# Attention's first stacks, queries and keys made inside the second LoRA stage, and LoRA products in four row blocks

## The chip, the cores and the metric

The kernel runs on one core of a Trainium2 chip. Its time is the device time of one execution in microseconds (us), as the median of several runs. The engines are TensorE (PE, with its weight loads as PEld), VectorE (DVE), ScalarE (ACT), GpSimd (POOL) and SyncE (SP), which here only issues DMAs.

## The reference, cut to what matters

A network of two layers works on 8 sequences of 256 tokens of width 128. Every stage takes a layer norm of the residual stream and adds its result to it. The order is: a state-space scan, a LoRA mixture (first time), a long convolution, the LoRA mixture (second time, same weights), a rotary attention with 16 heads of width 8, an attention over the batch, an expert mixture, a masked attention, and the last two again. The two stages that the change touches compute:

```
# LoRA mixture, x: (8, 256, 128) after the norm; 8 experts of rank 4
top1  = argmax(x @ gate.T + gate_b)             # one expert per token
down  = x @ lora_A[e].T                         # rank 4, of all experts: 32 rows
inter = relu(x @ wi.T + wi_b + down[top1] @ lora_B[top1].T)     # width 512
x     = residual + inter @ wo.T + wo_b
# rotary attention
q, k, v = x @ w_qkv.T                           # q and k turned by position
out     = softmax(q k / sqrt(8)) v @ w_out.T + b_out
```

## The kernel before

Tokens lie in 16 tiles of 128, four tiles (512 tokens, two sequences) to a group, so there are four groups. PSUM has 8 banks of 512 columns. Each stage is one block: every engine has its own list of instructions, written out in order, and semaphores tie them together; a stage starts on all engines when the one before it has ended on all. `attention` and `lora_ffn` are called one after the other by `network`.

**LoRA stage** (`lora_ffn`, run as f1 and f2). VectorE normalises the groups (L332), TensorE turns them (L341) and ScalarE copies them to `x_norm_t` (L348). The gate products (L844) put the four groups into four blocks of 32 PSUM rows: one bank gets the logits, one the 32 down rows of each group. VectorE picks each token's expert (L907 to L947, L913) and multiplies the down rows by that choice (L920), so `lora_down_t` holds the four groups' down rows in its four blocks of 32 rows. Then come four rounds, one per group: for each of the four blocks of the hidden width an up-product (`up`, L821) and a LoRA product (`lora`, L827) into the same bank. The LoRA product uses all 128 rows of `lora_down_t` against a weight tile that is zero outside the group's 32 rows. ScalarE applies the ReLU into `f_h` (L897). After each round TensorE multiplies the previous group by the second weights (`second`, L836); VectorE adds that to the residual (L925) and takes the statistics (L273 to L281), and GpSimd takes the power -1/2 (L288; the last group's at the next stage's start, L324). GpSimd also adds the output bias to the residual early in the stage (L814). Weights are loaded long before; SP loads the convolution's tile during f1 and does nothing in f2.

**Attention** (`attention`, run as at1 with rotary turns, later as at2 with a mask). For a sequence ("batch" b) TensorE makes q and k, each as two products (L1195) in bank 7; for b = 0 and 1 VectorE multiplies them by the turns (L1460) and splits them into three bf16 parts (L1471, L1475, L1479) with two additions on GpSimd (L1620, L1624). For b from 2 on ScalarE evacuates (L1505) and GpSimd does the rest (`split_parts`). SP stores the parts to DRAM (`puts`, L1304 and L1306) and loads them into one of three stacks (`gets`, L1317, L1319). GpSimd clears the stacks (L1608, L1609) and the value tile (L1627) first. Scores are made twice: once for the row maxima (`sq`, L1229, in four steps per batch of two units each, a unit being four products; VectorE takes the maximum, L1416), which SP copies into the stack (`maxima`, L1326), and once transposed for the exponentials (`st`, L1256). SP's order is written out: puts and gets of batches 0, 1 and 2, then maxima of batch 0, and so on.

Of the kernel before, what the change touches and what calls it, by code (L numbers as in the profile page):

```python
# [6 lines left out]
ALU = mybir.AluOpType  # L7
ACT = mybir.ActivationFunctionType
# [770 lines left out]
def lora_ffn(nc, m, name, prefetch=None):  # L779

    w = m.w
    with ExitStack() as own:
# [5 lines left out]
        down_t = sb("lora_down_t", [P, BANK])  # L788
        logits = sb("logits", [P, TILES, EXP])
# [5 lines left out]
        k = sems(nc, own, "lp xn xtp xt order g lc dc lt st hot ht dt hp h o x stats power", f"{name}_")  # L795
        ps = m.ps
        DOWN, LOG, LOG_TOK, HOT = 0, 1, 2, 3
        hidden_banks = (4, 5, 6, 7, 2, 3)
        HB_N = len(hidden_banks)

        with nc.Block() as block:
            if prefetch:
                @block.sync
                def _(sp):
                    prefetch(sp)

            @block.gpsimd
            def _(pool):
# [6 lines left out]
                                        .to_broadcast([P, TILES, DIM]), ALU.add).then_inc(k["order"], 1)  # L815
                for g in range(GROUPS - 1):
                    group_power(nc, pool, m, g, k["stats"], k["power"])

            def up(g, f):
                bank = hidden_banks[(g * FT + f) % HB_N]  # L820
                nc.tensor.matmul(ps[:, bank, :], w.wi[:, f * P:(f + 1) * P], m.xt[:, 2 * g:2 * g + 2, PAD:],  # L821
                                 start=True, stop=False, skip_group_check=True)

            def lora(g, f):
                bank = hidden_banks[(g * FT + f) % HB_N]
# [16 lines left out]
            def _(pe):  # L842
# [38 lines left out]
                second(pe, GROUPS - 1)  # L881

            @block.scalar
            def _(act):
# [6 lines left out]
                for g in range(GROUPS):  # L891
                    for f in range(FT):
                        n = g * FT + f
                        act.wait_ge(k["hp"], n + 1)
                        if g >= 2 and f == 0:
                            act.wait_ge(k["o"], g - 1)
                        nc.scalar.activation(h[:, g % 2, f, :], ps[:, hidden_banks[n % HB_N], :], ACT.Relu,  # L897
                                             bias=w.wi_b[:, f:f + 1]).then_inc(k["h"], 1)

            @block.vector  # L900
            def _(dve):
                for g in range(GROUPS):
                    normed_group(nc, dve, m, g, k["lp"], k["xn"])
                dve.wait_ge(k["lt"], 1)
# [17 lines left out]
                for g in range(GROUPS):  # L922
# [3 lines left out]
                    residual_stats(nc, dve, m, g, k["stats"], k["x"], g + 1)  # L926

# [180 lines left out]
def attention(nc, m, name, dram, a, rope):  # L1108
# [38 lines left out]
    with ExitStack() as own:  # L1147
# [147 lines left out]

        with nc.Block() as block:
            @block.sync
            def _(sp):
                def puts(b):
                    if b >= 2:  # L1300
                        sp.wait_ge(got[(b - 2) % STACKS], GOT * ((b - 2) // STACKS + 1))
                    for ready in (k["p0"], k["p1"], k["p2"]):
                        sp.wait_ge(ready, b + 1)
                    sp.dma_start(q_dram[b % 2].rearrange("c d h t -> (d h) c t"), parts[:, b % 2, 0]).then_inc(put[b % 2], 16)  # L1304
                    for c in range(PARTS):
                        sp.dma_start(k_dram[b % 2, :, c].rearrange("a d h t -> (d h) a t"), parts[:, b % 2, 1])\  # L1306
                            .then_inc(put[b % 2], 16)

                def gets(b):
                    r, part = b % STACKS, PARTS * HD  # L1310
# [1194 lines left out]
```

## Time and profile before

| | |
|---|---|
| median of 3 runs | 1204.62 us (1202.57 to 1207.83) |
| the profiled execution | 1206.05 us, its span 1204.7 us |
| TensorE (PE) busy | 922.8 us, 77% |
| VectorE (DVE) busy | 760.4 us, 63% |
| GpSimd (POOL) busy | 531.7 us, 44% |
| ScalarE (ACT) busy | 517.9 us, 43% |
| mean granted TensorE clock | 0.900 |

The span is the time from the first to the last instruction; the execution's own time includes what lies around it. Busy shares are means over stages with different limits. A granted clock of 1.00 is 2.4 GHz, 0.50 is 1.2 GHz. In a timeline row the columns are the start, the time to the last end, the engine, the line, the operation, output and inputs with their shapes, the number of instructions merged, and in brackets the idle time before and what ended it. A float32 product shows as two records.

### The profile page before, as it was taken

What the parts mean: (1) busy time and instruction counts of PE and PEld (TensorE: products, weight loads), DVE (VectorE), ACT (ScalarE), POOL (GpSimd) and SP (SyncE); (2) the same over time, 40 slices, a digit from 0 to 9 for tenths busy, and PEclk for the clock granted to TensorE, in tenths of its full rate; (3) what the DMA queues carried; (4) which work ended last, traced back from release to release, by engine and by line L of the source; (5) the groups of instructions that cost most, each with busy time, mean ns of one, the idle gap of its engine ahead of it and who ended that gap; (6) DMA issues with size and microseconds to landing.
All of it is one profiled execution on the core that took longest, in us unless ns stands there. A gap on an engine that the chain in (4) does not pass through costs nothing. (4 is left out here: it accounts for less than half of the span.)

```text
span 1204.7 us, 17818 instructions
## 1 busy us (share of the span) xinstructions
PE 922.8 (77%) x5990; PEld 569.0 (47%) x5990; DVE 760.4 (63%) x1632; ACT 517.9 (43%) x1006; POOL 531.7 (44%) x419
## 2 busy tenths in 40 slices
PE   3789898778982985788887948953688897884993
PEld 1234243233661463454543638832455564453981
DVE  5799999983247146777747773354666663776334
ACT  1787868322222311455565731221144445672220
POOL 3599999881134027536002026747131200212672
PEclk9898998898996986899998988985799999897897
DMA  6532423008200006242403011113523410001122
GB/s 227 185 116 70 142 67 136 26 1 220 59 2 1 1 1 159 75 123 70 105 2 140 2 36 43 50 46 90 134 68 84 118 42 2 0 2 42 41 49 77
DMA packets 69952, 86.02 MB, mean 71 GB/s; under 512 B 5696, under 2 KB 57896, under 8 KB 67176
## 3 DMA queue, kind: packets, MB, share of 16 engines
q1 hardware_dynamic: 66920, 78.84, 22.2%
q0 software_dynamic: 2944, 6.04, 1.9%
q8 instruction: 51, 0.84, 0.3%
q14 instruction: 37, 0.30, 0.1%
HBM read 65.30 MB, written 19.14 MB: 70 GB/s over the span
## 5 line engine op out<-in xcount | busy, mean ns | idle before, releaser
L1416 DVE TENSOR_REDUCE at_max<-psum 128x4 f32<-128x1024 f32 (+1 forms) x128 | 147.0, 1161 | 104.5 <-PE psum L1229 104.5
L1521 ACT ACTIVATE at_e<-psum 128x1024 f32<-128x1024 f32 (+1 forms) x128 | 122.7, 959 | 111.5 <-PE psum L1256 110.8
L456 POOL TENSOR_TENSOR h_state<-h_state,c_rows 128x1024 f32<-128x1024 f32 x64 | 152.3, 2401 | 13.2 <-DVE h_state L539 12.7
L288 POOL TENSOR_TENSOR ln_rstd<-ln_var_eps,minus_half 128x4 f32<-128x4 f32 x37 | 39.0, 1055 | 256.9 <-DVE ln_var_eps L281 256.9
L539 DVE TENSOR_TENSOR_SCAN h_state<-psum,h_state 128x1024 f32<-128x1024 f32 x64 | 144.4, 2282 | 2.0 <-ACT psum L734 0.5
L598 PE MATMUL psum<-h_state,ident 128*128 128x512 f32 x256 | 124.4, 616 | 1.6 <-POOL h_state L456 1.5
L734 ACT ACTIVATE psum<-delta,pack_early 128x510 f32<-128x510 f32 x128 | 82.4, 679 | 51.2 <-DVE h_state L539 51.0
L1229 PE MATMUL psum<-at_k_stack,at_q_stack 96*128 96x256 bf16 (+1 forms) x512 | 85.0, 285 | 4.4 <-DMA at_k_stack<-at_k_parts 4.4
L1256 PE MATMUL psum<-at_q_stack,at_k_stack 128*128 128x256 bf16 (+1 forms) x512 | 81.7, 272 | 8.1 <-DVE at_max L1416 7.0
L2169 ACT ACTIVATE ex_h_t<-psum 128x512 f32<-128x512 f32 x46 | 27.5, 597 | 127.6 <-PE psum L2086 127.6
L1270 PE MATMUL psum<-at_e,at_v 128*32 128x256 f32 (+1 forms) x1024 | 79.0, 383 | 0.4 <-ACT at_v L1536 0.3
L598 PEld LDWEIGHTS psum<-h_state,ident 128*128 128x128 f32 x256 | 49.0, 198 | 61.2 <-issue 52.6
L341 PE MATMUL psum<-ident,x_norm 128*128 128x128 f32 x112 | 25.2, 378 | 61.5 <-DVE x_norm L332 61.5
L2086 PE MATMUL psum<-ex_x_tile_t,ex_w_tile 128*128 128x128 f32 x368 | 70.4, 315 | 0.0
L2352 POOL DMA_INDIRECT ex_x_sorted<-token_rows,ex_source x46 | 48.0, 1044 | 41.9 <-DVE ex_source L2252 28.5
L2086 PEld LDWEIGHTS psum<-ex_x_tile_t,ex_w_tile 128*128 128x128 f32 x368 | 59.2, 202 | 2.5
L2363 POOL DMA_INDIRECT by_token<-ex_o,ex_home x46 | 46.5, 1010 | 31.3 <-DVE ex_o L2303 23.4
L1229 PEld LDWEIGHTS psum<-at_k_stack,at_q_stack 96*128 96x128 bf16 x512 | 47.6, 104 | 19.5 <-issue 11.3
L1256 PEld LDWEIGHTS psum<-at_q_stack,at_k_stack 128*128 128x128 bf16 x512 | 48.5, 100 | 17.0 <-DVE at_max L1416 9.0
L348 ACT ACTIVATE x_norm_t<-psum 128x512 f32<-128x512 f32 x28 | 16.6, 597 | 88.7 <-PE psum L341 88.7
L535 DVE TENSOR_TENSOR h_state<-psum,x_norm 128x1024 f32<-128x1024 f32 x44 | 53.0, 1203 | 2.4 <-PE psum L592 1.8
L341 PEld LDWEIGHTS psum<-ident,x_norm 128*128 128x128 f32 x112 | 18.5, 193 | 75.5 <-DVE x_norm L332 69.1
(310 smaller groups left out, 2076.2 us busy)
## 6 DMA issues: line engine op xcount, KB each, us to landing
c_rows<-bc_rows_scratch SPq DMA_DIRECT2D x32, 512.0 KB, 4.5
at_k_parts<-at_qk_parts SPq DMA_DIRECT2D x48, 192.0 KB, 6.7
at_q_stack<-at_q_parts SPq DMA_DIRECT2D x48, 192.0 KB
at_k_stack<-at_k_parts SPq DMA_DIRECT2D x16, 576.0 KB
toeplitz<-kernel_scratch SPq DMA_DIRECT2D x8, 1024.0 KB, 11.1
b_rows<-bc_rows_scratch SPq DMA_DIRECT2D x20, 256.0 KB, 4.9
e_w<-in_m_w_dram SPq DMA_DIRECT2D x2, 2048.0 KB, 10.0
at_q_parts<-at_qk_parts SPq DMA_DIRECT2D x16, 192.0 KB, 4.1
```

What stands on the lines that cost most here:

```text
L456: nc.gpsimd.tensor_tensor(h, h, cs[:, n:n + 1, :].to_broadcast([P, CH, BANK]), ALU.mult)\
L535: nc.vector.tensor_tensor(h.rearrange("p (c t) -> p c t", c=CH), b_row, du[:, q % 2], ALU.mult)\
L539: nc.vector.tensor_tensor_scan(h, decay_banks(unit).rearrange("p c t -> p (c t)"), h, 0.0, ALU.mult, ALU.add).then_inc(s["ss_h"], 1)
L598: ins = nc.tensor.matmul(ps[:, ACCUMULATED + c, :], m.ident[:], hs[:, unit % SLOTS, c * BANK:(c + 1) * BANK], start=False, stop=False, ski ...
L734: nc.scalar.activation(decay_banks(unit)[:, c, :].rearrange("p (b t) -> p b t", b=QB)[:, :, 1:], delta[:, q % 2, c, :].rearrange("p (b t) ...
L1229: ins = nc.tensor.matmul(bank[:, g, 0:key_end[i]], q_stack[0:MAXROW, r, h, i * P:(i + 1) * P], k_stack[0:MAXROW, r, h, 0:key_end[i]], star ...
L1256: ins = nc.tensor.matmul(bank[:, g, lo:], k_stack[:, r, h, i * P:(i + 1) * P], q_stack[:, r, h, lo:], start=(g == 0 and not MASKED), stop= ...
L1270: ins = nc.tensor.matmul(ps[32 * g:32 * g + 32, OB, region + lo:region + SEQ], v[:, b % 2, i, first:first + 32], e[:, s % 2, i, g, lo:], s ...
L1416: nc.vector.tensor_reduce(mx[:, i, GS * j:GS * j + GS], slot_heads(("sq", s, i))[:, :, 0:key_end[i]], AX.X, ALU.max).then_inc(k["mx"], 1)
L1521: nc.scalar.activation(e[:, s % 2, i, :, lo:], slot_heads(unit)[:, :, lo:], ACT.Exp, scale=SCALE).then_inc(k["ex"], 1)
L2086: ins = nc.tensor.matmul(bank, w1[:, i % 2, f * P:(f + 1) * P], xt[:, i % 2, :], start=False, stop=True, skip_group_check=True)
L2352: nc.gpsimd.indirect_dma_start(xs[:, i % AHEAD, :], None, e.rows, bass.IndirectOffsetOnAxis(ap=source[:, i:i + 1], axis=0))\
```

## The change

The call of the second LoRA stage moves into `attention`, behind the allocation of the first attention's tiles and semaphores, and gets an object `ahead` with pieces of the attention. Inside f2, GpSimd clears all stacks and the value tile after its bias add. In the round of group 2 TensorE turns attention's group 0 and makes q of batch 0; in the round of group 3 it makes k of batch 0, and q and k of batch 1. ScalarE copies the turned group, VectorE normalises groups 0 and 1, evacuates both batches and makes the parts of batch 0 with GpSimd, and SP stores and loads batch 0's parts. The attention's own block then starts with groups 2 and 3, the parts of batch 1 and the projections of batch 2. Bank 7 is no longer among f2's later hidden banks, as the projections use it.

In both LoRA stages the down rows of each group are repeated in all four blocks of 32 rows (a product with four identities side by side, then a copy by ScalarE). LoRA product f of a round then uses block f alone, and the four products of a round follow each other after the round's four up-products. The second attention (at2) keeps its order. The helpers `sp_puts`, `sp_gets`, `dve_evacuate`, `dve_parts`, `clear_stack`, `clear_values` and `pool_parts` hold the instructions that stood in the block before.

```diff
-def lora_ffn(nc, m, name, prefetch=None):
+def lora_ffn(nc, m, name, prefetch=None, ahead=None):
...
+        four_times = sb("four_times", [P, FT, ER])
+        down_rows = sb("lora_down_rows", [P, GROUPS, BANK])
...
-        hidden_banks = (4, 5, 6, 7, 2, 3)
-        HB_N = len(hidden_banks)
+        rotated = (2, 3, 4, 5, 6) if ahead else (2, 3, 4, 5, 6, 7)
+        hidden_banks = [4, 5, 6, 7] + [rotated[n % len(rotated)] for n in range(FT * (GROUPS - 1))]
+
+        def used_until(n):
+            return max((i + 1 for i in range(n) if hidden_banks[i] == hidden_banks[n]), default=0)
...
+            if ahead:
+                @block.sync
+                def _(sp):
+                    ahead.sp_first(sp)
...
+                if ahead:
+                    ahead.pool_clear(pool)
                 for g in range(GROUPS - 1):
                     group_power(nc, pool, m, g, k["stats"], k["power"])
+                    if ahead and g == 1:
+                        ahead.pool_parts(pool, 0)
...
+            def repeat_down(g):
+                rows = slice(g * ER, (g + 1) * ER)
+                nc.tensor.matmul(ps[:, g, :], four_times[rows].rearrange("p f r -> p (f r)"), down_t[rows, :],
+                                 start=True, stop=True, skip_group_check=True).then_inc(k["rp"], 1)
+
             def lora(g, f):
-                bank = hidden_banks[(g * FT + f) % HB_N]
-
-                nc.tensor.matmul(ps[:, bank, :], w.lora_b[:, g, f * P:(f + 1) * P], down_t[:], start=False, stop=True,
-                                 skip_group_check=True).then_inc(k["hp"], 1)
+                bank, rows = hidden_banks[g * FT + f], slice(f * ER, (f + 1) * ER)
+                nc.tensor.matmul(ps[:, bank, :], w.lora_b[rows, f, f * P:(f + 1) * P], down_rows[rows, g, :], start=False,
+                                 stop=True, skip_group_check=True).then_inc(k["hp"], 1)
...
+                pe.wait_ge(k["sel"], 1)
                 pe.wait_ge(k["dt"], 1)
                 for g in range(GROUPS):
+                    repeat_down(g)
+                for g in range(GROUPS):
+                    if g == 1:
+                        pe.wait_ge(k["dr"], GROUPS)
                     for f in range(FT):
                         n = g * FT + f
                         if g:
-                            if n >= HB_N:
-                                pe.wait_ge(k["h"], n - HB_N + 1)
+                            if used_until(n):
+                                pe.wait_ge(k["h"], used_until(n))
                             up(g, f)
+                        if ahead and g == 3 and f == 1:
+                            ahead.pe_k(pe, 0)
+                    pe.wait_ge(k["dr"], GROUPS if g else 1)
+                    for f in range(FT):
                         lora(g, f)
+                    if ahead and g == 2:
+                        pe.wait_ge(k["h"], FT)
+                        ahead.pe_turn(pe)
+                    if ahead and g == 3:
+                        pe.wait_ge(ahead.evacuated_k, 1)
+                        ahead.pe_q(pe, 1)
                     if g:
                         second(pe, g - 1)
+                    if ahead and g == 2:
+                        ahead.pe_q(pe, 0)
+                    if ahead and g == 3:
+                        ahead.pe_k(pe, 1)
                 second(pe, GROUPS - 1)
...
+                    act.wait_ge(k["rp"], g + 1)
+                    nc.scalar.activation(down_rows[:, g, :], ps[:, g, :], ACT.Copy).then_inc(k["dr"], 1)
...
+                    if ahead and g == 2:
+                        ahead.act_copy(act)
...
+                for g in range(GROUPS):
+                    rows = slice(g * ER, (g + 1) * ER)
+                    ins = nc.vector.tensor_copy(four_times[rows], m.ident[rows, rows].rearrange("p (a r) -> p a r", a=1)
+                                                .to_broadcast([ER, FT, ER]))
+                ins.then_inc(k["sel"], 1)
...
+                    if ahead and g < 2:
+                        dve.wait_ge(k["power"], g + 1)
+                        ahead.dve_norm(dve, g)
+                    if ahead and g == 1:
+                        ahead.dve_evacuate(dve, 0)
+                        ahead.dve_parts(dve, 0)
+                    if ahead and g == 2:
+                        ahead.dve_evacuate(dve, 1)
...
-def attention(nc, m, name, dram, a, rope):
+def attention(nc, m, name, dram, a, rope, first=None):
...
+        def pool_clear(pool):
+            for r in range(STACKS):
+                clear_stack(r)
+            nc.gpsimd.memset(zero[:], 0.0).then_inc(k["zero"], 1)
+            clear_values(pool)
+
+        def sp_first(sp):
+            sp_puts(sp, 0)
+            sp_gets(sp, 0)
+
+        def pe_first_turn(pe):
+            turn_group(nc, pe, m, 0, MISC, k["xn"], k["xtp"])
+
+        def pe_first_q(pe, b):
+            pe.wait_ge(k["xt"], 1)
+            pe_q(pe, b)
+
+        if first:
+            ahead = Net()
+            ahead.sp_first, ahead.pool_clear, ahead.pool_parts = sp_first, pool_clear, pool_parts
+            ahead.pe_turn, ahead.pe_q, ahead.pe_k, ahead.evacuated_k = pe_first_turn, pe_first_q, pe_k, k["ke"]
+            ahead.act_copy = lambda act: copy_group(nc, act, m, 0, MISC, k["xtp"], k["xt"])
+            ahead.dve_norm = lambda dve, g: normed_group(nc, dve, m, g, k["lp"], k["xn"])
+            ahead.dve_evacuate, ahead.dve_parts = dve_evacuate, dve_parts
+            first(ahead)
...
-                puts(0)
-                gets(0)
+                if not first:
+                    puts(0)
+                    gets(0)
...
-                turn_group(nc, pe, m, 0, 0, k["xn"], k["xtp"])
+                if not first:
+                    turn_group(nc, pe, m, 0, 0, k["xn"], k["xtp"])
                 turn_group(nc, pe, m, 1, 1, k["xn"], k["xtp"])
-                pe.wait_ge(k["xt"], 1)
-                pe_q(pe, 0)
-                pe_k(pe, 0)
+                if not first:
+                    pe.wait_ge(k["xt"], 1)
+                    pe_q(pe, 0)
+                    pe_k(pe, 0)
                 turn_group(nc, pe, m, 2, 2, k["xn"], k["xtp"])
                 turn_group(nc, pe, m, 3, 3, k["xn"], k["xtp"])
-                for b in (1, 2):
+                for b in (2,) if first else (1, 2):
...
+                for g in range(2 if first else 0, GROUPS):
                     normed_group(nc, dve, m, g, k["lp"], k["xn"])
+                if first:
+                    dve_parts(dve, 1)
+                else:
+                    for b in range(2):
+                        dve_evacuate(dve, b)
+                        dve_parts(dve, b)
...
-                for g in range(GROUPS):
+                for g in range(1 if first else 0, GROUPS):
...
+                if first:
+                    pool_parts(pool, 1)
+                else:
+                    pool.wait_ge(k["xn"], GROUPS)
+                    clear_stack(0)
+                    nc.gpsimd.memset(zero[:], 0.0).then_inc(k["zero"], 1)
+                    for b in range(2):
+                        pool_parts(pool, b)
+                        clear_stack(b + 1)
+                    clear_values(pool)
...
-        lora_ffn(nc, m, "f2")
-
-        attention(nc, m, "at1", dram, m.w.a1, True)
+        attention(nc, m, "at1", dram, m.w.a1, True, first=lambda ahead: lora_ffn(nc, m, "f2", ahead=ahead))
```

## Rows read from the trace of the kernel before

**Rows 1.** Busy time by stage: window, length, engines' busy us (instructions), clock, DMA
```profile
401.00:442.20 41.20, 38.59 (x184) 24.95 (x184) 8.71 (x44) 10.99 (x16) 3.03 (x3) 1.00 0.00 0
442.20:467.60 25.40, 14.17 (x40) 9.36 (x40) 13.21 (x26) 3.59 (x6) 19.38 (x15) 0.62 0.37 96
```

**Rows 2.** Timeline of TensorE, the first attention's start
```profile
443.41 0.66 PE L341 MATMUL psum<-ident,x_norm 128*128 128x128 f32 x4 [3.81 <-DVE x_norm L332]
...
461.23 2.07 PE L1195 MATMUL psum<-x_norm_t,pack_late 128*128 128x256 f32 x4 [0.69 <-ACT at_raw L1505]
467.66 2.72 PE L1229 MATMUL psum<-at_k_stack,at_q_stack 96*128 96x256 bf16 x12 [4.36 <-DMA at_k_stack<-at_k_parts]
...
480.56 2.40 PE L1229 MATMUL psum<-at_k_stack,at_q_stack 96*128 96x256 bf16 x12
...
489.05 1.04 PE L1256 MATMUL psum<-at_q_stack,at_k_stack 128*128 128x256 bf16 x4 [0.98 <-DMA at_q_stack<-at_max_rows]
```

**Rows 3.** Timeline of SP's DMA issues, the first attention's start
```profile
455.05 0.37 SPq L1304 DMA_DIRECT2D at_q_parts<-at_qk_parts  x1
...
459.19 1.13 SPq L1317 DMA_DIRECT2D at_q_stack<-at_q_parts  x3
...
463.00 0.39 SPq L1304 DMA_DIRECT2D at_q_parts<-at_qk_parts  x1
...
469.57 1.12 SPq L1317 DMA_DIRECT2D at_q_stack<-at_q_parts  x3
...
482.13 7.40 SPq L1326 DMA_DIRECT2D at_q_stack<-at_max_rows  x6
```

**Rows 4.** Timeline of TensorE, the rounds of both LoRA stages
```profile
291.72 3.70 PE L827 MATMUL psum<-f_lora_down_t,pack_late 128*128 128x512 f32 x8 [0.78 <-DVE f_lora_down_t L920]
...
401.01 3.70 PE L827 MATMUL psum<-f_lora_down_t,pack_late 128*128 128x512 f32 x8 [0.78 <-DVE f_lora_down_t L920]
...
411.41 3.73 PE L836 MATMUL psum<-pack_late,f_h 128*128 128x128 f32 x32
...
432.29 7.31 PE L836 MATMUL psum<-pack_late,f_h 128*128 128x128 f32 x64
```

**Rows 5.** Timeline of TensorE, last gate products of the first LoRA stage
```profile
282.42 2.66 PE L844 MATMUL psum<-x_norm_t,pack_late 128*32 128x512 f32 x12
```

**Rows 6.** Timeline of ScalarE, the second LoRA stage
```profile
393.54 0.60 ACT L888 ACTIVATE f_logits_t<-psum 128x512 f32<-128x512 f32 x1 [1.14 <-PE psum L844]
...
402.17 0.69 ACT L897 ACTIVATE f_h<-psum,pack_late 128x512 f32<-128x512 f32 x1 [7.18 <-PE psum L827]
```

**Rows 7.** Timeline of VectorE, the second LoRA stage and the attention's start
```profile
396.75 0.48 DVE L907 TENSOR_TENSOR f_logits<-psum,pack_rows_late 128x32 f32<-128x32 f32 x4 [8.67 <-PE psum L861]
...
415.25 0.69 DVE L925 TENSOR_TENSOR x_res<-x_res,psum 128x512 f32<-128x512 f32 x1 [14.30 <-PE psum L836]
...
417.37 0.16 DVE L281 TENSOR_SCALAR ln_var_eps<-ln_mean_var 128x4 f32<-128x4 f32 x1
...
442.24 4.19 DVE L332 TENSOR_SCALAR x_norm<-x_res,ln_mean_var,ln_rstd 128x128 f32<-128x128 f32 x16 [0.32 <-PEq L801]
...
450.56 1.79 DVE L1471 TENSOR_TENSOR at_qk_parts<-at_raw 128x512 bf16<-128x512 f32 x1
```

**Rows 8.** Timeline of GpSimd, the second LoRA stage and the attention's start
```profile
417.61 1.02 POOL L288 TENSOR_TENSOR ln_rstd<-ln_var_eps,minus_half 128x4 f32<-128x4 f32 x1 [24.92 <-DVE ln_var_eps L281]
...
446.49 1.80 POOL L1608 MEMSET at_q_stack<- 128x2048 f32 x1 [3.26 <-DVE x_norm L332]
```

**Rows 9.** Timeline of TensorE after two idle stretches; busy time of windows after them
```profile
796.12 2.62 PE L2154 MATMUL psum<-x_norm,ident 128*128 128x512 f32 x3 [3.09 <-DMA x_norm<-by_token]
1183.58 1.98 PE L2154 MATMUL psum<-x_norm,ident 128*128 128x512 f32 x4 [2.70 <-DMA x_norm<-by_token]
...
796.60:799.80 3.20, 3.20 (x5) 1.31 (x4) 1.67 (x11) 0.00 (x0) 0.14 (x1) 0.50 0.37 109
1184.00:1192.00 8.00, 3.54 (x8) 1.03 (x6) 6.95 (x41) 0.00 (x0) 2.42 (x3) 1.00 0.32 92
```

More of the change, by code:

```diff
@@ L903, in _ @@
                     normed_group(nc, dve, m, g, k["lp"], k["xn"])
+                for g in range(GROUPS):
+                    rows = slice(g * ER, (g + 1) * ER)
+                    ins = nc.vector.tensor_copy(four_times[rows], m.ident[rows, rows].rearrange("p (a r) -> p a r", a=1)
+                                                .to_broadcast([ER, FT, ER]))
+                ins.then_inc(k["sel"], 1)
                 dve.wait_ge(k["lt"], 1)
@@ L1294, in pe_out, with sp_puts @@
             ins.then_inc(k["out"], 1)
+        def sp_puts(sp, b):
+            if b >= 2:
+                sp.wait_ge(got[(b - 2) % STACKS], GOT * ((b - 2) // STACKS + 1))
+            for ready in (k["p0"], k["p1"], k["p2"]):
+                sp.wait_ge(ready, b + 1)
+            sp.dma_start(q_dram[b % 2].rearrange("c d h t -> (d h) c t"), parts[:, b % 2, 0]).then_inc(put[b % 2], 16)
+            for c in range(PARTS):
+                sp.dma_start(k_dram[b % 2, :, c].rearrange("a d h t -> (d h) a t"), parts[:, b % 2, 1])\
+                    .then_inc(put[b % 2], 16)
@@ new lines, in sp_gets @@
+        def sp_gets(sp, b):
+            r, part = b % STACKS, PARTS * HD
+            sp.wait_ge(put[b % 2], PUT * (b // 2 + 1))
+            if b < STACKS:
+                sp.wait_ge(k["clear"], 2 * (r + 1))
+            else:
+                sp.wait_ge(k["st"], KT * JS * (b - STACKS + 1))
+            for c in range(PARTS):
+                sp.dma_start(q_stack[c * part:(c + 1) * part, r, :, :].rearrange("p h t -> p (h t)"),
+                             q_dram[b % 2].rearrange("c d h t -> (c d) (h t)")).then_inc(got[r], 16)
+            sp.dma_start(k_stack[0:STACK, r, :, :].rearrange("p h t -> p (h t)"),
+                         k_dram[b % 2].rearrange("a c d h t -> (a c d) (h t)")).then_inc(got[r], 16)
@@ new lines, in dve_evacuate @@
+        def dve_evacuate(dve, b):
+            for n, (done, evacuated) in enumerate(((k["qp"], k["qe"]), (k["kp"], k["ke"]))):
+                dve.wait_ge(done, b + 1)
+                if rope:
+                    nc.vector.tensor_tensor(raw[:, b, n, :], misc, a.turns, ALU.mult).then_inc(evacuated, 1)
+                else:
+                    shift = a.bq[:, 0:1] if n == 0 else 0.0
+                    ins = nc.vector.tensor_scalar(parts[:, b, n, 0, :], misc[:, 0:SEQ], shift, None, ALU.add)
+                    if n:
+                        ins.then_inc(k["p0"], 1)
+                    nc.vector.tensor_scalar(qk[:, b, n, :], misc[:, 0:SEQ], shift, None, ALU.add)\
+                        .then_inc(evacuated, 1)
@@ new lines, in dve_parts @@
+        def dve_parts(dve, b):
+            dve.wait_ge(k["qe"], b + 1)
+            dve.wait_ge(k["ke"], b + 1)
+            if rope:
+                nc.vector.tensor_tensor(parts[:, b, :, 0, :], raw[:, b, :, 0:SEQ], raw[:, b, :, SEQ:], ALU.add)\
+                    .then_inc(k["p0"], 1)
+                dve.wait_ge(k["full"], b + 1)
+            dve.wait_ge(k["p0"], b + 1)
+            nc.vector.tensor_tensor(parts[:, b, :, 1, :], qk[:, 0 if rope else b], parts[:, b, :, 0, :], ALU.subtract)\
+                .then_inc(k["p1"], 1)
+            dve.wait_ge(k["p1"], b + 1)
+            dve.wait_ge(k["rest"], b + 1)
+            nc.vector.tensor_tensor(parts[:, b, :, 2, :], qk_rest[:], parts[:, b, :, 1, :], ALU.subtract)\
+                .then_inc(k["p2"], 1)
@@ new lines, in pool_parts @@
+        def pool_parts(pool, b):
+            pool.wait_ge(k["ke"], b + 1)
+            if b:
+                pool.wait_ge(k["p2"], b)
+            if rope:
+                nc.gpsimd.tensor_tensor(qk[:, 0], raw[:, b, :, 0:SEQ], raw[:, b, :, SEQ:], ALU.add)\
+                    .then_inc(k["full"], 1)
+                pool.wait_ge(k["full"], b + 1)
+            pool.wait_ge(k["p0"], b + 1)
+            nc.gpsimd.tensor_tensor(qk_rest[:], qk[:, 0 if rope else b], parts[:, b, :, 0, :], ALU.subtract)\
+                .then_inc(k["rest"], 1)
@@ L1299, in puts @@
                 def puts(b):
[L1300 to L1307, printed above, removed]
[L1309 to L1320 removed]
+                    sp_puts(sp, b)
+                def gets(b):
+                    sp_gets(sp, b)
                 def maxima(b, half):
```

78 lines of the change are left out of this document (15 added, 63 removed).

## Prediction

> **What bounds the kernel now.** I read the page first for shares: TensorE 77%, VectorE 63%, the rest under half, so nothing is full and only single stages can be worth something. The chain of waits on the page describes the last expert stage and says nothing of this change, so I went on to the busy table by stage. In [rows 1] the second LoRA stage after its routing (401.0 to 442.2) has TensorE busy for 38.6 of 41.2 us with VectorE under 9 and GpSimd at 3; the first attention's start (442.2 to 467.6) has TensorE at 14.2 of 25.4, GpSimd at 19.4 and a granted clock of 0.62. The first is bound by TensorE, the second by a chain. The timelines then name that chain. In [rows 2] the turning transposes start at 443.41, 1.2 us after VectorE's first normalisation [rows 7], and the first score product starts at 467.66, released by the load of the first key stack. In between lie two batches' projections, their parts on VectorE and GpSimd, and the trip through DRAM: parts ready and stored at 455.05, loads issued at 459.19 [rows 3]. The start, from 442.24 to 467.66, costs 25.4 us.
>
> **Part 1: LoRA products in row blocks, both stages.** Before, each of the four rounds of a stage issues four LoRA products of 512 columns, eight records in 3.70 us [rows 4]: 3.43 us plus a tail of 0.27, so 0.86 us a product. Every product uses all 128 rows, of which 96 hold zeros. After, four products of a round lie in four blocks of 32 rows and write four banks. No row of the trace shows blocks of rows beside one another. The nearest is the gate line: six products of 512 columns in four blocks of 32 columns take 2.66 us [rows 5], where six one after another would be 5.1. So a round is worth between 0.86 (all four at once) and 3.43 (one after another), or with the 0.27 tail uncovered 4 x 1.13 = 4.5. I take 0.95, near the gate row.
>
> The Trainium skill (TensorE: Matmul & The Clock Gate, Part 3) puts four row tiles with 512 columns at 3.07 times the speed of one after another. By that a round is 1.12 and the gain below is 1.0 us smaller; no row here shows it for blocks of rows.
>
> Something new lies ahead of the first round. Once the masked down-projection is ready, four repeat products run (first result at 1.13), ScalarE copies each (0.60 for 128x512, [rows 6]), and only then comes LoRA round 0: copies done at about 1.13 + 4 x 0.60 = 3.6, round 0 finished at 2.8. TensorE's next group starts at 3.6 where it started at 3.43: +0.2. The other three rounds save 3 x (3.43 - 0.95) = 7.4. Each stage: **-7.2**. The ReLUs now come four at a time, 4 x 0.69 = 2.8 us [rows 6], under a second product of 3.6 (half of the 7.31 in [rows 4]), so hidden. Four small VectorE copies for the selector fall into an 8.67 us idle stretch [rows 7]; uncovered they would cost under 1 us. The first LoRA stage has no added work besides: its -7.2 goes straight to the end, since the next stage starts from its last statistics.
>
> **Part 2: what is put into the second LoRA stage.** GpSimd's clearing (six memsets at 1.80 [rows 8], the value tile and small ones: some 13 us) lands after its bias add, in its 24.92 us of idle before 417.61 [rows 8]: free, with VectorE's routing beside it; bounds 0 to 1.1 (what VectorE lost once beside GpSimd, part 3). On TensorE the added work is in order, so it costs in full:
> - a turn of four transposes, 0.6 ([rows 2], without its tail), after a wait for VectorE. From the end of a second product VectorE takes 2.3 for add and statistics (415.25 to 417.53, [rows 7]), GpSimd's power 1.0 [rows 8], four normalisations 1.1, handoffs 0.3: 4.7; TensorE has 3.43 + 0.95 to do meanwhile. Wait 0.3.
> - q and k of two batches, 4 x 0.86 = 3.4.
> - k of batch 0 needs q evacuated by VectorE, which is queued behind add, statistics, power and normalisation of group 1: 4.7 + 0.69 = 5.4 after the second product; TensorE has q and two up-products, 2.6. Wait **2.9**, with two up-products, the LoRA round and a second product queued behind it.
> - k of batch 1 needs q's evacuation, queued behind VectorE's third add and statistics: 2.3 + 0.69 + 0.2 = 3.2, and TensorE has nothing between. Wait **3.2**, with the last second product behind it.
>
> Sum 10.4. Two stops of about 3 us may also lower the clock: after 3.09 us of idle the granted clock was 0.50 (1.2 GHz), after 2.70 it stayed at 1.00 [rows 9]. If it drops at both, some 3.4 us of work each runs at half speed, 1.7 lost each; bounds 0 to 5, I take 2. The second stage: -7.2 + 10.4 + 2 = **+5.2**. SP stores and loads batch 0's parts meanwhile; it has nothing else queued there.
>
> **Part 3: what the attention's start becomes.** From VectorE's first normalisation: groups 2 and 3 take 8 x 0.26 = 2.1 [rows 7]; GpSimd's add for batch 1 begins in the middle, and the row in which VectorE worked beside that add shows 1.79 where like operations take 0.69 [rows 7], so +1.1 (bounds 0 to 1.3). Then the last turn 0.7 [rows 2], q of batch 2 at 2.07 and its evacuation 0.7, k at 2.07 and its evacuation 0.7 (half-clock rows [rows 2], the nearest, as TensorE stays mostly idle; at full clock 1.0 less each). With handoffs 9.6 instead of 25.4: **-15.8**. Batch 0's stack landed long before. Late next is batch 1's stack: parts at 7.7, store to load 4.1 to 6.6, load to use 8.5 [rows 3], so 20.3 to 22.7; it is wanted 13.7 us after the first score (the second of the three units in the 480.56 row, [rows 2]), at 23.3. It just fits.
>
> GpSimd then starts batch 2's parts at once instead of after the memsets, so SP passes its stores and loads about 1 us earlier against the scores, and the row maxima queued behind them (482.13, [rows 3]) too; TensorE waited 0.98 for those [rows 2]: **-1.0**.
>
> **Sum:** -7.2 + 5.2 - 15.8 - 1.0 = -18.8, from the profiled execution's 1206.05 (span 1204.7 and 1.35 around it) 1187.3. That execution lies 1.4 above the median of 1204.62; from the median it is 1185.8. I forecast **1186**. With the bounds above (no clock drop, no GpSimd contention, full clock in the start, rounds of 0.86) it falls to 1180; with 5 us of clock, two tails of 0.27 per round for 4.3 us, and a late stack, it rises to 1195.
>
> **Rivals.**
> 1. *Row blocks don't overlap.* Nothing but the column row speaks against it. Then the repeats take 3.43, round 0 another 3.43, and the group after starts at 6.9 instead of 3.43; the other rounds save nothing: +3.4 per stage. With 10.1 inserted (the turn no longer waits), 2 of clock and the start's -16.8: 6.8 + 10.1 + 2 - 16.8 = +2.1, **1207** from the median: no change.
> 2. *Each block product pays its own tail* (slower). If changing the block empties the array, a product costs 1.13: repeats and round 0 take 9.0 instead of 3.43, three rounds 4.5 instead of 3.43, +8.9 per stage; 17.8 + 10.1 + 2 - 16.8 = +13.1, **1218**. With s us per product the change is 40s - 32: it decides against the kernel from s = 0.8 and is visibly slower from 0.95. Against it: the column blocks show no tail each. The Trainium skill (TensorEngine Tiling, Key Properties) says that a change of tiling mode drains the engine, which speaks for some such price.
> 3. *The inserted work costs more*: TensorE stays at half clock from the first stop to the stage's end. Two k, one q, two up-products, a LoRA round and two second products are 12.4 us at full clock and as much again at half, of which 2 are in the sum: +10, **1196**, still faster. For it: VectorE's queue stands behind both stops.
>
> **Chances.** Forecast 0.70 (own range 1180 to 1195), rival 1 0.13, rival 2 0.07, rival 3 0.10. Differences under 0.5% (6 us) can't be told from none here: faster (below 1198.6) 0.78, same 0.14, slower 0.08. Range 1177 to 1202: forecast and rival 3, nearly all; left out are rivals 1 and 2.
>
> **What would show it.** Row blocks: the records of a round's LoRA products start within 0.1 us of each other, and a round from up-products to up-products is 7.9 us, not 10.44 (half of 411.41 to 432.29, [rows 4]). Inserted work: TensorE waits of about 3 us ahead of both k projections, released by VectorE; a stage end 3 to 7 us later against the first LoRA product. Start: first score under 10 us after the first normalisation, released by ScalarE's evacuation and not by a load. Wrong would be LoRA records 0.43 us apart, a score step that waits for the second stack, or a first score over 15 us in.

## The result: 0.6% faster, where 1.5% was forecast

After the change the median of 12 runs is 1203.59 us (1194.64 to 1210.75), beside 1207.63 us of the kernel before in 12 runs on the same chip: a ratio of 0.9944, 95% interval 0.992 to 0.9967. The forecast was 1186 us in a range of 1177 to 1202; the kernel became faster, but by about 7 us by that ratio (4 between the two medians), and it lies outside the range. The profiled execution took 1201.1 us. Two lines of its page, the span and the busy shares:

```profile
span 1199.8 us, 17876 instructions
PE 909.7 (76%) x6006; PEld 562.5 (47%) x6006; DVE 781.4 (65%) x1640; ACT 519.5 (43%) x1014; POOL 530.4 (44%) x419
```

TensorE lost 13 us of work, and VectorE gained 21, though it was given little to do. The table sets the stretches of the two profiled executions against the steps of the prediction. Each is read from the timeline, from the first row of one kind to the first (or the end) of the next; a stage's "first normalisation" is VectorE's first row of L332 in it.

| stretch (us) | before | after | change | predicted |
|---|---|---|---|---|
| f1, first product with the chosen down rows to the end of the last second product | 38.6 | 31.9 | -6.7 | -7.2 |
| f2, first normalisation to first such product | 17.1 | 23.7 | **+6.6** | 0 |
| f2, that product to the end of the last second product | 38.6 | 46.0 | +7.4 | +5.2 |
| attention, first normalisation to first score | 25.4 | 9.4 | -16.0 | -15.8 |
| first score to first transposed score | 21.4 | 21.2 | -0.2 | -1.0 |
| from there to the next stage's first normalisation | 148.0 | 145.8 | -2.2 | 0 |
| f1's first normalisation to the end of the span | 930.2 | 920.3 | -9.9 | -18.8 |

(What the last line holds beyond the others is +1.2 spread over stretches that nothing touches.) Ahead of f1's first normalisation, in a stage that no kernel here changes, the mark itself lies at 274.5 us before, at 279.5 after and between 275.4 and 281.6 in the eight experiments, so single spans carry a noise of some us, and the stretches are the better evidence.

The timeline of TensorE after the change, some rows of f1, of f2 and of the attention (in brackets the idle time before and what ended it):

```profile
296.76 1.14 PE L839 MATMUL psum<-f_lora_down_t,f_four_times 32*128 32x512 f32 x8 [0.87 <-DVE f_lora_down_t L966]
...
303.63 1.14 PE L844 MATMUL psum<-f_lora_down_rows,pack_late 32*128 32x512 f32 x8
...
308.38 3.60 PE L834 MATMUL psum<-x_norm_t,pack_late 128*128 128x512 f32 x8
...
404.18 1.11 PE L884 MATMUL psum<-ident,f_hot_wide 128*128 128x128 f32 x4 [7.36 <-DVE f_hot_wide L959]
406.16 2.09 PE L839 MATMUL psum<-f_lora_down_t,f_four_times 32*128 32x512 f32 x8 [0.87 <-DVE f_lora_down_t L966]
408.89 2.09 PE L844 MATMUL psum<-f_lora_down_rows,pack_late 32*128 32x512 f32 x8 [0.64 <-ACT f_lora_down_rows L929]
410.91 4.37 PE L834 MATMUL psum<-x_norm_t,pack_late 128*128 128x512 f32 x8
...
434.32 1.13 PE L1249 MATMUL psum<-x_norm_t,pack_late 128*128 128x256 f32 x4 [2.63 <-DVE at_raw L1377]
...
445.84 1.54 PE L1249 MATMUL psum<-x_norm_t,pack_late 128*128 128x256 f32 x4 [2.97 <-DVE at_raw L1377]
447.17 5.01 PE L853 MATMUL psum<-pack_late,f_h 128*128 128x128 f32 x32
...
464.24 2.74 PE L1283 MATMUL psum<-at_k_stack,at_q_stack 96*128 96x256 bf16 x12 [0.69 <-ACT at_raw L1627]
...
485.42 1.03 PE L1310 MATMUL psum<-at_q_stack,at_k_stack 128*128 128x256 bf16 x4 [1.63 <-DMA at_q_stack<-at_max_rows]
```

Four products in row blocks take 1.14 us together, where the eight records of [rows 4] took 3.70. The two stops ahead of k (2.63 and 2.97) are there, and the first score waits for ScalarE and not, as in [rows 2], for a load. What was not foreseen is the row at 404.18: TensorE stands still for 7.36 us ahead of the choice transposes, and the rows behind it take about twice what f1's take. The wait is ended by VectorE's `hot_wide`, so the next view is VectorE's timeline, in f1 and in f2:

```profile
283.59 5.23 DVE L947 COPY f_four_times<-ident 32x128 f32<-32x128 f32 x4
...
294.54 0.63 DVE L959 COPY f_hot_wide<-f_hot 128x128 f32<-128x128 f32 x4
...
386.56 11.90 DVE L947 COPY f_four_times<-ident 32x128 f32<-32x128 f32 x4
398.49 0.48 DVE L953 TENSOR_TENSOR f_logits<-psum,pack_rows_late 128x32 f32<-128x32 f32 x4
...
399.98 0.29 DVE L999 TENSOR_REDUCE f_best<-f_hot 128x16 f32<-128x128 f32 x1
400.30 0.29 DVE L1001 TENSOR_TENSOR f_hot<-f_hot,f_best 128x128 f32<-128x128 f32 x1
400.62 3.50 DVE L959 COPY f_hot_wide<-f_hot 128x128 f32<-128x128 f32 x4
```

and GpSimd's timeline of the same stretch of f2:

```profile
386.73 4.51 POOL L823 TENSOR_TENSOR x_res<-x_res,pack_rows_late 128x2048 f32<-128x2048 f32 x1 [3.12 <-DVE x_norm L332]
391.19 1.80 POOL L1402 MEMSET at_q_stack<- 128x2048 f32 x1
...
400.15 1.80 POOL L1403 MEMSET at_k_stack<- 128x2048 f32 x1
...
401.96 2.02 POOL L1406 MEMSET at_v<- 128x2176 f32 x1
```

In f2 of the kernel before, VectorE's widening copies and TensorE's choice transposes behind them read:

```profile
398.89 0.63 DVE L913 COPY f_hot_wide<-f_hot 128x128 f32<-128x128 f32 x4
...
399.57 0.66 PE L867 MATMUL psum<-ident,f_hot_wide 128*128 128x128 f32 x4 [1.14 <-DVE f_hot_wide L913]
```

Beside GpSimd's clears four widening copies take 3.50 us instead of 0.63, and four selector copies of a 32-row tile take 11.90, beside the bias add and then the clears, where f1's take 5.23 beside the bias add alone. The logits, which had 8.67 us of idle time ahead of them in [rows 7], now have none. Counted from the first normalisation they start 16.0 us in instead of 12.9 (+3.2), the widening adds 2.9, and transposes at 1.11 instead of 0.66 add 0.45: that is the +6.6. VectorE's reduces and two-operand rows between them keep their 0.29.

The busy table of two windows (length, then busy time of TensorE, its weight loads, VectorE, ScalarE and GpSimd, then the granted clock):

```profile
396.00:401.90 5.90, 0.82 (x2) 0.00 (x0) 5.65 (x13) 0.00 (x0) 5.90 (x5) 1.00 0.00 0
402.10:412.20 10.10, 6.51 (x22) 2.55 (x23) 2.71 (x3) 3.27 (x7) 2.11 (x4) 0.50 0.00 0
```

While VectorE and GpSimd are full, TensorE is nearly idle. In the last 2 us of its wait the clock falls to 0.50 (1.2 GHz), and it is still there for the first 8 us of the work behind the wait (404.18 to 412.2). From the repeat products to the end of the first up-products takes 9.1 us in f2 (406.16 to 415.28), 6.9 in f1: another 2.2 us, which is the difference between +7.4 and +5.2.

### The profile page after: what moved, and what is told of

Read it like the earlier page. It is cut to its first block and busy times, and to the rows that moved or that the text cites. A ratio compares the mean times of both kernels' runs of the same rounds, so it can differ in the third digit from the quotient of the medians.

```text
span 1199.8 us, 17876 instructions
## 1 busy us (share of the span) xinstructions
PE 909.7 (76%) x6006; PEld 562.5 (47%) x6006; DVE 781.4 (65%) x1640; ACT 519.5 (43%) x1014; POOL 530.4 (44%) x419
## 5 line engine op out<-in xcount | busy, mean ns | idle before, releaser
L2470 POOL DMA_INDIRECT by_token<-ex_o,ex_home x46 | 46.4, 1008 | 31.6 <-DVE ex_o L2410 21.2
```

The costliest lines, as they stand in the source:

```text
L2470: nc.gpsimd.indirect_dma_start(e.by_token, bass.IndirectOffsetOnAxis(ap=home[:, i:i + 1], axis=0), o[:, i % OUTS, :], None).then_inc(scatt ...
```

## The experiments

The theory formed from these views: GpSimd's clears hold VectorE's copies back, and with them the routing, TensorE and its clock, at some 9 us (6.6 + 2.2); the rest of the sum came out about as forecast. The rivals: the row blocks or the inserted work give less than thought; or VectorE's new work is too long by itself, clears or not.

**The clears moved behind the routing.** One wait on GpSimd, for VectorE's masking of the down rows.

```diff
                 if ahead:
+                    pool.wait_ge(k["dt"], 1)
                     ahead.pool_clear(pool)
```

> The changed kernel, but GpSimd begins its clears only after the masked down rows are ready. Theory A (GpSimd's clears hold up VectorE's copies, the selector's and the widening of the choice): in the second LoRA stage TensorE's wait ahead of the choice's transposes falls from 7.36 us to about 1.1, the granted clock stays at 1.00 there, the first repeat product comes 17.3 us after the stage's first normalisation instead of 23.7, and the time is some 9 us under the changed kernel's, about 0.987 of the kernel before. Theory B (the new copies into 32 partitions are slow by themselves, or the bias add of GpSimd holds them up): the 7.36 us wait stays and the time is that of the changed kernel.

Measured: 1194.43 us beside 1209.56, ratio 0.9875 (0.9851 to 0.9899). TensorE's timeline of this kernel:

```profile
396.88 0.66 PE L885 MATMUL psum<-ident,f_hot_wide 128*128 128x128 f32 x4 [1.15 <-DVE f_hot_wide L960]
398.41 1.14 PE L840 MATMUL psum<-f_lora_down_t,f_four_times 32*128 32x512 f32 x8 [0.87 <-DVE f_lora_down_t L967]
```

The 7.36 us wait is 1.15 again, and the repeats run at 1.14 instead of 2.09. The first normalisation to the first product is 17.0 us, as before the change. Where the clears stand decides about 0.7% of the time, about as much as the whole change had given (0.6%). Not all of the 8.8 us came back inside f2: from its first normalisation to the attention's it takes 65.2 us instead of 72.4, 7.2 less. Behind the first stop (2.63 us again) the clock now fell: k took 1.68 instead of 1.13 and the two up-products behind it 3.07 instead of 1.88.

**The clears alone.** The kernel before, with seven clears of a spare tile behind the bias add of f2 and nothing else.

```diff
+                if clears:
+                    for n in range(6):
+                        nc.gpsimd.memset(cleared[:, 2048 * n:2048 * (n + 1)], 0.0)
+                    nc.gpsimd.memset(cleared[:, 6 * 2048:], 0.0)
```

> The kernel before, with seven memsets of the same sizes on a spare tile put behind GpSimd's bias add of the second LoRA stage and nothing else. Theory A: the four widening copies of VectorE take about 3.5 us instead of 0.63, TensorE's wait ahead of the choice's transposes is about 4.0 instead of 1.14 and the first LoRA product comes 2.9 later; tensor_tensor and reduce rows of the routing keep their 0.29. Theory B: no row of the routing changes.

Measured: 1216.43 us in one execution beside 1209.56. VectorE's and then TensorE's and GpSimd's timelines:

```profile
398.91 0.29 DVE L952 TENSOR_TENSOR f_hot<-f_hot,f_best 128x128 f32<-128x128 f32 x1
399.24 6.95 DVE L918 COPY f_hot_wide<-f_hot 128x128 f32<-128x128 f32 x4
```

```profile
406.25 1.11 PE L872 MATMUL psum<-ident,f_hot_wide 128*128 128x128 f32 x4 [7.47 <-DVE f_hot_wide L918]
```

```profile
393.40 10.53 POOL L819 MEMSET f_cleared<- 128x2048 f32 x6
403.87 1.91 POOL L820 MEMSET f_cleared<- 128x2176 f32 x1
```

The copies took twice what was expected: they end at 406.19, 0.4 us after the last clear (405.78). The copies are not slowed by a factor, they are held, here to the end of seven clears that follow one another without a gap. The eight LoRA records behind the wait took 6.60 us instead of 3.70, at a granted clock of 0.55. So clears alone, on the old kernel, make the wait and the lower clock.

**The same copies on ScalarE, the clears left in place.** This asks the question from the other side: if VectorE's copies are what is held, an engine that is not held makes the clears harmless.

```diff
+                    ins = nc.scalar.activation(four_times[rows], ...
...
+                    ins = nc.scalar.activation(
+                        hot_wide[:, c].rearrange("p g (e r) -> p g e r", r=RANK),
...
-                    ins = nc.vector.tensor_copy(four_times[rows], ...
...
-                    ins = nc.vector.tensor_copy(
-                        hot_wide[:, c].rearrange("p g (e r) -> p g e r", r=RANK),
```

> The changed kernel with its clears where they are, but the selector's four copies and the four widening copies done by ScalarE in both LoRA stages. Theory A (it is VectorE's copies that meet the clears): TensorE's wait ahead of the choice's transposes in the second LoRA stage is 1.1 to 2 us though the clears still run beside the routing, the clock stays at 1.00, and the first repeat product comes 17.3 to 18.5 us after the first normalisation. If the clears hold up all of VectorE's work, the wait stays above 4 us.

Measured: 1192.45 us in one execution beside 1209.56. ScalarE's and TensorE's timelines:

```profile
398.14 0.91 ACT L934 ACTIVATE f_hot_wide<-f_hot 128x128 f32<-128x128 f32 x4 [2.75 <-DVE f_hot L1002]
```

```profile
399.10 0.66 PE L884 MATMUL psum<-ident,f_hot_wide 128*128 128x128 f32 x4 [1.41 <-ACT f_hot_wide L934]
400.68 1.14 PE L839 MATMUL psum<-f_lora_down_t,f_four_times 32*128 32x512 f32 x8 [0.93 <-DVE f_lora_down_t L967]
```

With GpSimd clearing from 392.2 to 405.0, the four copies took 0.91 us on ScalarE and TensorE's wait was 1.41. The first repeat product comes 17.2 us after the first normalisation. The amount of copying is not the cause, nor GpSimd's being busy; it is VectorE's copies beside GpSimd's clears.

The expected clock of 1.00 did not hold. Though no wait here is longer than 1.41, the clock was 0.59 from 402.4 to 404.3: the first LoRA round took 1.89 instead of 1.14 and the up-products behind it 4.60 instead of 3.70. In this stretch the rows were slow behind all four waits of 7.2 to 10.6 us (the changed kernel, the clears alone above, and two kernels below), and at full clock in four of the five experiments without such a wait. So the 2.2 us of clock come with the wait, but not with it alone.

**The row blocks alone**, in both stages, with the attention started as before.

```diff
-        attention(nc, m, "at1", dram, m.w.a1, True, first=lambda ahead: lora_ffn(nc, m, "f2", ahead=ahead))
+        lora_ffn(nc, m, "f2")
+        attention(nc, m, "at1", dram, m.w.a1, True)
```

> The changed LoRA stages with row blocks, but the second one called by itself and the attention started as before. Both theories: each LoRA stage ends 6.7 us sooner against its first repeat product (as the first one does in the changed kernel), so 13 us under the kernel before, ratio 0.989; the selector's copies take 5.2 us in both stages and are hidden. If the row blocks' gain is given back later, the ratio is above 0.995.

Measured: 1196.48 us beside 1209.56, ratio 0.9895 (0.9872 to 0.9917). Both stages take 31.9 us from the first product to the end, as f1 does in the changed kernel. A part of the change gives nearly twice what the whole gives: the rest of it, as built, costs time.

**The attention's pieces alone**, with LoRA products over all 128 rows as before.

```diff
...
-                nc.tensor.matmul(ps[:, bank, :], w.lora_b[rows, f, f * P:(f + 1) * P], down_rows[rows, g, :], ...
+                nc.tensor.matmul(ps[:, bank, :], w.lora_b[:, g, f * P:(f + 1) * P], down_t[:], ...
...
```

> The attention's pieces inside the second LoRA stage with clears where the change has them, but the LoRA products of before (128 rows, no repeats, no selector copies). Theory A: the widening copies alone meet the clears, 3.5 to 7 us instead of 0.63, so the first LoRA product comes 3 to 6.5 us later; two stops of about 2.6 and 3.0 us stand ahead of the k projections; the attention's start takes 9.4 us to the first score instead of 25.4. Sum against before: +3 to +6.5, about +10 inserted, 0 to +4 of half clock, -16: between -3 and +4 us, no change that can be measured. If row blocks and inserted work were independent of the clears, it would be -6.

Measured: 1211.02 us in one execution beside 1209.87. VectorE's and TensorE's timelines:

```profile
403.36 6.68 DVE L944 COPY f_hot_wide<-f_hot 128x128 f32<-128x128 f32 x4
```

```profile
410.09 1.11 PE L884 MATMUL psum<-ident,f_hot_wide 128*128 128x128 f32 x4 [7.19 <-DVE f_hot_wide L944]
```

Without selector copies in front, the widening copies alone wait 6.05 us longer, nearly what the two groups lose together in the changed kernel (3.2 + 2.9): the clears end when they end, and whichever copies stand there pay. Of the two stops the first is 0.91 here and not the expected 2.6, the second 2.97.

**The two stops.** With the clears late, k of batch 0 now goes behind the last LoRA round, q of batch 1 behind the third second product, k of batch 1 behind the last one, evacuated at the attention's start: each is issued where its evacuation is already done.

```diff
-                        if ahead and g == 3 and f == 1:
-                            ahead.pe_k(pe, 0)
...
                     if ahead and g == 3:
-                        pe.wait_ge(ahead.evacuated_k, 1)
-                        ahead.pe_q(pe, 1)
+                        ahead.pe_k(pe, 0)
...
+                    pe.wait_ge(ahead.evacuated_k, 1)
+                    ahead.pe_q(pe, 1)
                 second(pe, GROUPS - 1)
+                if ahead:
+                    ahead.pe_k(pe, 1)
...
```

> The late clears of e1 and another order of the inserted projections: k of batch 0 after the last LoRA round, q of batch 1 after the third second product, k of batch 1 after the last one, its evacuation by VectorE at the start of the attention's block. If the two stops of 2.6 and 3.0 us ahead of the k projections cost what the timeline shows, and the half clock after them (1.5 to 3 us) goes with them, the second LoRA stage ends about 7 us sooner against its first repeat product than in e1 and the time is about 1187, ratio 0.981. If VectorE's queue sets the stage's end and the stops only covered that, it gains under 2 us on e1.

Measured: 1183.81 us beside 1209.87, ratio 0.9782 (0.9742 to 0.9821). TensorE's timeline of this kernel, end of f2 and start of the attention, and SP's issues:

```profile
421.47 1.13 PE L1250 MATMUL psum<-x_norm_t,pack_late 128*128 128x256 f32 x4
422.44 3.73 PE L854 MATMUL psum<-pack_late,f_h 128*128 128x128 f32 x32
426.01 1.03 PE L1250 MATMUL psum<-x_norm_t,pack_late 128*128 128x256 f32 x4
426.88 3.73 PE L854 MATMUL psum<-pack_late,f_h 128*128 128x128 f32 x32
...
466.25 1.03 PE L1311 MATMUL psum<-at_q_stack,at_k_stack 128*128 128x256 bf16 x4 [5.58 <-DMA at_q_stack<-at_max_rows]
```

```profile
457.07 1.12 SPq L1369 DMA_DIRECT2D at_q_stack<-at_q_parts  x3
458.24 0.36 SPq L1371 DMA_DIRECT2D at_k_stack<-at_k_parts  x1
458.65 4.22 SPq L1466 DMA_DIRECT2D at_q_stack<-at_max_rows  x6
```

No row of f2's rounds waits at a k any more, and the second products keep 3.73 us. The stage from first normalisation to the attention's first takes 55.9 us, against 58.4 before, 72.4 after the change and 65.2 with late clears alone. But the score step grew from 21.2 to 24.6 us: SP's queue issues the row maxima behind batch 2's loads, and the first transposed score waits 5.58 us for them. So one wait was removed and a part of it came back further on.

**This order with the clears where the change has them.**

```diff
                 if ahead:
-                    pool.wait_ge(k["dt"], 1)
                     ahead.pool_clear(pool)
```

> The changed kernel with the order of e5 but its clears where they are. The stage's first repeat product stays at about 23.7 us after the first normalisation, with TensorE's 7.4 us wait and the half clock after it; from that product to the end it is as short as in e5. So it lies 9 us over e5, at about the time of e1 or some us under it.

Measured: 1192.61 us in one execution beside 1209.87, 8.8 above the kernel with both. VectorE's and TensorE's timelines:

```profile
382.40 17.69 DVE L947 COPY f_four_times<-ident 32x128 f32<-32x128 f32 x4
```

```profile
402.94 1.12 PE L884 MATMUL psum<-ident,f_hot_wide 128*128 128x128 f32 x4 [10.61 <-DVE f_hot_wide L959]
```

This wait is larger than expected. The routing has not been changed here; this time the selector copies were held to the very end of the clears (400.09, the last clear's at 399.8), where those of the changed kernel got through between two of them. The second of the four selector copies by itself, in f1 and in f2 of the changed kernel and here:

```profile
283.81 4.54 DVE L947 COPY f_four_times<-ident 32x128 f32<-32x128 f32 x1
...
386.78 8.03 DVE L947 COPY f_four_times<-ident 32x128 f32<-32x128 f32 x1
```

```profile
382.62 16.96 DVE L947 COPY f_four_times<-ident 32x128 f32<-32x128 f32 x1
```

The other three of f1 take 0.22 each. Each of these copies began 0.05 us after GpSimd's bias add, and each ended 0.08 us behind the end of one of GpSimd's instructions: of the add itself in f1, of the second clear in f2 (394.73), of the value tile's clear here (399.50). So the bias add holds copies too, and the four selector copies of f1 take 5.23 us for that reason. How long copies are held beside a row of clears is thus not fixed, from 7.4 to 10.6 us of TensorE's waiting for the same instructions.

**The maxima ahead of batch 2's loads.** The wait that had moved is taken away on SP's queue.

```diff
                 puts(2)
+                if first:
+                    maxima(0, 0)
                 gets(2)
...
-                    if w < BATCH:
+                    if w < BATCH and not (first and w == 0):
                         maxima(w, 0)
```

> e5, with SP's first row maxima of batch 0 issued between the stores and the loads of batch 2's parts in the first attention. In e5 the first transposed score came 24.6 us after the first score, with 5.6 us of TensorE waiting for those maxima, which SP issued at 458.65 behind loads that waited for their stores. If that order is what gave part of the start's gain back, the first transposed score comes about 20 us after the first score, and the time is some 4 us under e5, about 1180, ratio 0.975. If the transposed scores are bound by something else, the wait moves to another releaser and the time stays at e5's.

Measured: 1180.20 us beside 1208.72, ratio 0.976 (0.9722 to 0.9797), the lowest median of all these kernels; the intervals do not part it from the kernel before it (0.9742 to 0.9821). SP's issues and TensorE's timeline:

```profile
451.64 2.47 SPq L1466 DMA_DIRECT2D at_q_stack<-at_max_rows  x3
454.85 1.13 SPq L1369 DMA_DIRECT2D at_q_stack<-at_q_parts  x3
```

```profile
459.44 1.05 PE L1311 MATMUL psum<-at_q_stack,at_k_stack 128*128 128x256 bf16 x4
```

The maxima now start ahead of the loads, the first transposed score has no wait, and the step is 19.0 us. That the wait is gone is shown; what it is worth in the whole time is too small for these runs.

## Why the prediction was wrong

**The step that failed** is the sentence that priced GpSimd's clears: "free, with VectorE's routing beside it; bounds 0 to 1.1". The 24.92 us of idle in [rows 8] were there, and the clears fitted into them. But idle time of the engine that does the work does not say what the work does to another engine. The bound of 1.1 came from one row in which VectorE's two-operand add ran beside GpSimd [rows 7], and it was carried over to copies, which behave otherwise: 2.9 and 3.2 us in the changed kernel, 6.95 for 0.63 us of copies in the clears alone. The same holds for "uncovered they would cost under 1 us", said of the selector copies: by themselves they would have cost 0.9 (4 x 0.22), but beside the bias add alone they take 5.23 us in f1, still under VectorE's idle time, and beside add and clears 11.90, no longer under it.

The Trainium skill (SBUF — State Buffer, Who interferes with whom) says that VectorE and GpSimd share a pair of ports as an exclusive lock, which VectorE's copies and casts can need and its reduces never do, and a two-operand operation only against a GpSimd instruction that reads. The trace agrees on each kind: beside clears the widening copies were held for up to 6.3 us (6.95 less 0.63), and reduces and two-operand rows kept 0.29. This rule spoke against the change and should have stood beside the bound. As the 16.96 us show, a copy can stand through more than one of GpSimd's instructions, so the whole row of them is the price to allow for.

**What followed from it** were 6.6 us of later routing and 2.2 us at the lower clock, 8.8 of the 8.9 us by which the profiled stretch from f1 on missed the sum (-9.9 instead of -18.8); the other differences, below, nearly cancel. The 6.6 are shown by the late clears; the 2.2 less firmly, since the clock fell elsewhere in that kernel and in this stretch of another without the wait. With the clears late, the stretch from f1 on is 910.7 us long in the profile, 19.5 under before's 930.2. The medians are less kind (ratio 0.9875, about 15 us): what of these 4 us is noise of single executions, and what the sum still had too high, stays open.

**Point by point:**
- *Row blocks*: the mechanism was right. They overlap, and rivals 1 and 2 are out: 38.6 us became 31.9. A round, however, costs 1.07 us (from its LoRA products at 311.91 to the second product at 312.98), not 0.95, and a round from up-products to up-products 8.28, not 7.9. The Trainium skill's factor for four row tiles (TensorE: Matmul & The Clock Gate, Part 3) is 3.07; here 3.43 / 1.07 is 3.2, so the estimate of 1.12 by the Trainium skill's factor was nearer than the 0.95 taken from the gate row.
- *Inserted work*: the two stops were forecast at 2.9 and 3.2 and measured 2.63 and 2.97, the turn's wait at 0.3 and measured 0.28. The clock fell only after the second stop: there a second product took 5.01 instead of 3.73 and the k projection 1.54 instead of 1.13, 1.7 together, where 2 was taken for both. With late clears it fell after both, and 1.7 were lost at each, as the prediction had priced that case. Rival 3 (half clock from the first stop to the end) did not come; the product between the stops took 3.73.
- *The attention's start*: 9.4 us for 9.6, ended by ScalarE's evacuation, as was asked of it. Its eight normalisations took 3.09 us where 2.1 was their share of [rows 7], and GpSimd's add beside them was priced at 1.1; in the two fastest experiments, where no such add ran beside them, they took 2.14. No score step up to the first transposed one waits for a second stack.
- *The maxima*: SP starts them 13.6 us after the first score instead of 14.5, but TensorE's wait rose from 0.98 to 1.63 and the step gained 0.2, not 1.0. SP's row of six still takes 7.42 us, so an earlier start alone was not an earlier end by as much.
- *Not foreseen*: the 2.2 us gained between the first transposed score and the next stage. Their cause stays open.

## What to carry to other kernels

An idle engine is not a free one: when work moves beside another engine, list what that engine executes in the window by kind of operation, and price each kind by a row of the same kind beside the same work, or take the whole length of the moved work as the upper bound. Copies on VectorE that feed TensorE's critical path do not belong beside a run of GpSimd clears or its long add; put the clears behind the last such copy, or the copies on ScalarE. And when work is put ahead into a full stage, issue each piece where its input is already done, then look at the queue of the next stage for the wait that has moved there.

## What the runs showed of the hardware

- Copies on VectorE and clears on GpSimd need not take turns: a copy that takes 0.22 us alone stood 16.96 us through the bias add and eight clears, and in another execution 8.03 through the add and two of them. It ended 0.08 us behind the end of one of GpSimd's instructions each time, but not always the next one, and no factor on the copies' own time describes it.
- A stop of TensorE can cost more than its length: after 7.36 us idle the clock was 0.50 for 8 us more, after 2.63 it stayed at 1.00 in the changed kernel and was 0.62 over the next 4.5 us in the one with late clears, and after 2.97 it was 0.73 in the mean over the next 6.3 us, as [rows 9] had shown it to go either way.
- Four float32 products in blocks of 32 rows run side by side although each shows as two records: 1.14 us for four with 512 columns, 1.07 when others follow, against 3.43 one after another.
